# Row maxima in half tiles, the output bias row early, and other queue orders in a fused cross-attention and block-quantised FFN kernel

**Profiler page.** The page is one execution under the profiler, slowest core; times in us unless marked ns, Lnnn a source line. Parts: engine busy times, 40 slices in busy tenths (PEclk is TensorE's granted clock), DMA queues, the critical chain, the costliest instruction groups (busy, mean ns, idle before and its releaser), DMA issues.

```text
span 78.5 us, 1645 instructions; the slowest of 8 cores (77.7 to 78.5 us)
## 1 busy us (share of the span) xinstructions
PE 58.1 (74%) x477; PEld 39.2 (50%) x477; DVE 43.1 (55%) x104; ACT 32.8 (42%) x70; POOL 40.8 (52%) x78
## 2 busy tenths in 40 slices
PE   0999980883996945599997799383929976994960
PEld 0334660851764622469864696273816323663840
DVE  2021497189944494700024483915587997999340
ACT  4100005344044550440047022269598784994710
POOL 5775456900697990730029999990067060775000
PEclk9999999999559999955999999999999999999998
DMA  0879989476000000000000000000000000001222
GB/s 0 135 106 299 240 203 364 98 238 263 17 0 0 0 0 0 0 0 8 0 4 0 0 0 0 0 0 0 8 0 0 0 0 0 4 0 62 68 76 69
DMA packets 2408, 4.44 MB, mean 57 GB/s; under 512 B 468, under 2 KB 1376, under 8 KB 2272
## 3 DMA queue, kind: packets, MB, share of 16 engines
q1 hardware_dynamic: 2088, 4.20, 19.5%
q10 hardware_dynamic: 312, 0.14, 1.0%
HBM read 3.81 MB, written 0.52 MB: 55 GB/s over the span
## 4 chain that ended last, share of the span: by engine, by line
PE 47%; DVE 18%; issue 15%; POOL 9%; ACT 6%; DVEq 1%; POOLq 0%; ACTq 0%
PE ps L413 10%; PE ps L445 5%; PE ps L498 4%; POOL wp_nat L353 3%; PE ps L531 3%; PE ps L513 3%; PE ps L580 3%; DVE h_mag L947 2%; PE ps L675 2%; ACT hid L830 2%; PE ps L688 2%; DVE neg_max L979 2%; POOL x_in L324 2%; DVE xq L1044 2%; PE ps L453 2%
## 5 line engine op out<-in xcount | busy, mean ns | idle before, releaser
L413 PE MATMUL ps<-idle 128*128 128x512 bf16 x24 | 7.5, 486 | 1.9 <-DVE idle L1112 1.9
L229 POOL TENSOR_TENSOR hq<-hid,h_mag 128x768 bf16<-128x768 f32 (+1 forms) x4 | 5.5, 1372 | 6.2 <-DVE h_mag L951 6.2
L270 POOL TENSOR_TENSOR rstd<-mv,neg_half 128x1 f32<-128x1 f32 (+1 forms) x6 | 3.6, 603 | 7.1 <-DVE mv L1015 4.1
L445 PE MATMUL ps<-xnT,wqT 128*128 128x256 f32 x16 | 5.1, 462 | 2.8 <-ACT xnT L788 2.5
L353 POOL TENSOR_TENSOR wf_nat<-wf_nat,w_mag 128x512 f32<-128x512 f32 x4 | 4.2, 1046 | 4.8 <-DVE w_mag L951 4.8
L806 ACT ACTIVATE prob<-ps 128x512 f32<-128x512 f32 x10 | 5.4, 597 | 2.8 <-PE ps L498 2.8
L324 POOL TENSOR_TENSOR x_in<-x_in,out_row 128x256 f32<-128x256 f32 x4 | 2.8, 728 | 6.7 <-ACT out_row L810 6.7
L991 DVE RECIPROCAL rsum<-ps 128x128 f32<-128x128 f32 x2 | 1.9, 958 | 7.8 <-PE ps L540 7.8
L413 PEld LDWEIGHTS ps<-idle 128*128 128x128 bf16 x24 | 2.8, 121 | 6.0 <-issue 4.6
L580 PE MATMUL ps<-woT,attnT 128*128 128x256 f32 x16 | 3.9, 388 | 2.2 <-DVE attnT L998 2.2
L985 DVE TENSOR_REDUCE neg_max<-ps 128x8 bf16<-128x616 f32 x4 | 3.2, 796 | 4.2 <-PE ps L453 4.2
(11 more groups left out here) (135 smaller groups left out, 148.4 us busy)
## 6 DMA issues: line engine op xcount, KB each, us to landing
wf_nat<-w_fc SPq DMA_DIRECT2D x2, 512.0 KB, 9.9
wp_nat<-w_proj SPq DMA_DIRECT2D x1, 1024.0 KB, 6.3
out<-y SPq DMA_DIRECT2D x4, 128.0 KB, 1.9
x_in<-x SPq DMA_DIRECT2D x2, 128.0 KB, 4.4
wkT<-wk SPq DMA_DIRECT2D x1, 256.0 KB, 6.4
wqT<-wq SPq DMA_DIRECT2D x1, 256.0 KB, 6.9
x_in<-x SPq DMA_DIRECT2D x1, 256.0 KB, 7.1
wvT<-wv SPq DMA_DIRECT2D x1, 256.0 KB, 9.6
```

The lines of the kernel that those rows point to most:

```text
L229: return engine.tensor_tensor(hq[:, t, cols].rearrange("p (b k) -> p b k", k=BLK), hid[:, t, cols].rearrange("p (b k) -> p b k", k=BLK), h ...
L413: mm(ps[:, PV0, :], idle[:, 0:P], idle[:, :], start=True, stop=True)
L445: i = mm(ps[:, Q0 + n, 0:HALF], wqT[:, k, n * P:(n + 1) * P], xnT[:, k, half(u)], start=(k == 0), stop=(k == KC - 1))
```

**Timings so far.**

| what | us |
|---|---|
| median of 2 runs (81.65 to 81.71) | 81.68 |
| the profiled execution's own time | 80.03 |
| its span, slowest core (all cores 77.7 to 78.5) | 78.5 |
| busy in it: PE / DVE / ACT / POOL | 58.1 / 43.1 / 32.8 / 40.8 |
| transposes of the first half's maxima start (L481) | 23.78 |
| transposes of the second half's maxima start (L481) | 31.64 |
| first output projection starts (L580) / first residual (L1003) | 43.69 / 44.97 |
| second reciprocal of sums starts (L991), 0.96 long | 50.12 |
| its spreading product starts (L554), 1.13 long | 51.23 |
| normalise of tile 2 starts (L998) | 53.72 |
| projections of tiles 2 and 3 start (L580), 1.96 for both | 54.29 |
| first FFN product starts (L626) | 58.74 |

**Task.**

```python
x = x + xattn(layernorm(x), ctx)           # 16 heads of 16, 77 keys, D = 256
x = x + ffn(layernorm(x))
# xattn: Q, K, V = linear(...); weights = softmax(Q K^T / 4); attn = weights V; attn @ Wo.T + bo
# ffn:
def block_quant(v, m_bits=3, bk=32):       # along the last dimension
    amax = max(|v|) over each block of 32
    scale = exp2(floor(log2(max(amax, 2**-126))) - m_bits)
    return round(v / scale) * scale
h = block_quant(x) @ block_quant(w_fc).T + b_fc          # 256 -> 1024
h = gelu(h)
return block_quant(h) @ block_quant(w_proj).T + b_proj   # 1024 -> 256
```

**Modification.** Maxima of all four tiles are taken in halves of two banks, in banks 2 and 4 for the first two tiles and in bank 0 for the others. On VectorE the four reductions of tiles 0 and 1 stand ahead of the first weight block maximum, and rest_keys moves from ScalarE to VectorE. out_bias moves ahead of the second half of the maxima, into bank 6, its copy behind exponential 3, and the four bias_x ahead of all round_weights on GpSimd; the last round_weights stands ahead of root2(0), and root2/root_power of tile 1 ahead of round_x(0). The main fills' products are issued ahead of the rest fills'. weight_transpose, xq_transpose, weight_copy and gelu_table are issued earlier, and VectorE's second reciprocal later. The arithmetic stays: eight weight quarters with two passes each, and plain transposes.

```diff
-FILL_BANK = [2, 3, 4, 5, 7, 2, 3, 4, 5, 1]
+FILL_BANK = [2, 3, 4, 5, 7, 2, 3, 4, 5, 2]
+MAX_BANK = [2, 4, 2, 4, 0, 0, 0, 0]
# GpSimd
             folds()
+            bias_x(0)
+            bias_x(1)
+            bias_x(2)
+            bias_x(3)
             round_weights(0, 0)
...
             round_weights(1, 0)
-            bias_x(0)
-            bias_x(1)
             round_weights(1, 2)
-            bias_x(2)
-            bias_x(3)
             round_weights(1, 1)
+            round_weights(1, 3)
             root2(0)
             root_power(0)
-            round_weights(1, 3)
             root2(1)
+            root_power(1)
             round_x(0)
-            root_power(1)
+            round_x(1)
# TensorE, functions
+            def max_scores(t, part):
+                s = 2 * t + part
+                if s == 0:
+                    pe.wait_ge(s_xTc, 2)
+                    for n in range(G):
+                        pe.wait_ge(s_qb[n], 1)
+                elif s == 1:
+                    pe.wait_ge(s_krest, G)
+                elif s < 4:
+                    pe.wait_ge(s_mx, s - 1)
+                elif s == 4:
+                    for n in range(G):
+                        pe.wait_ge(s_qb[n], 2)
+                        pe.wait_ge(s_qc[n], 2)
+                else:
+                    pe.wait_ge(s_mx, s)
+                max_products(t, range(2 * part, 2 * part + 2), MAX_BANK[s])
...
+            def main_values(u):
+                pe.wait_ge(s_exp, MAIN_FILLS[u][-1] + 1)
+                if u:
+                    pe.wait_ge(s_att, 1)
+                else:
+                    pe.wait_ge(s_vm, 2)
+                    pe.wait_ge(s_obc, 1)
...
+            def main_sums(u):
+                if u:
+                    pe.wait_ge(s_attn, 2)
+                else:
+                    pe.wait_ge(s_exp, REST_FILL[0] + 1)
+                    pe.wait_ge(s_sums, 3 * WAYS)
...
+            def rest_sums(u):
...
+            def rest_values_out(u):
# TensorE, the order from the first maxima on, after the change
+            max_scores(0, 0)
+            max_scores(0, 1)
             q_project(1, 0)
+            max_scores(1, 0)
+            max_scores(1, 1)
             q_project(1, 1)
             values_inputs()
             values_main()
             max_transpose(0)
+            values_rest()
+            max_scores(2, 0)
             scores_main(0)
+            max_scores(2, 1)
+            out_bias()
+            max_scores(3, 0)
             scores_rest(0)
+            main_values(0)
+            max_scores(3, 1)
+            main_sums(0)
             max_transpose(1)
+            rest_sums(0)
             scores_main(1)
+            rest_values_out(0)
             scores_rest(1)
             spread_reciprocals(0)
+            weight_transpose(0, 0)
+            main_values(1)
             wo_project(0)
             wo_project(1)
+            weight_transpose(0, 1)
+            main_sums(1)
+            rest_sums(1)
+            rest_values_out(1)
+            weight_transpose(1, 0)
             spread_reciprocals(1)
+            weight_transpose(1, 1)
+            xq_transpose(0)
             wo_project(2)
+            xq_transpose(1)
             wo_project(3)
             ffn1(0, 0)
# ScalarE
             for x in range(4):
                 exp(x)
+            out_bias_copy()
+            exp(4)
             max_copy(1)
...
             exp(9)
+            gelu_table()
+            weight_copy(0, 0)
             ln2_centre(0)
+            weight_copy(0, 1)
+            ln2_centre(1)
             ln2_divide(0)
-            ln2_centre(1)
             ln2_divide(1)
             attended_copy(1)
...
# VectorE
+            maxima(0, 0)
+            maxima(0, 1)
+            maxima(1, 0)
+            maxima(1, 1)
             weight_block_max(0, 0)
...
+            ln2_block_max(1)
             ln2_scale(0)
             ln2_magnitudes(0)
-            reciprocal_sums(1)
-            ln2_block_max(1)
             ln2_scale(1)
             ln2_magnitudes(1)
+            reciprocal_sums(1)
             normalise(2)
```

More of the change, by code:

```diff
@@ L383, in _ @@
             round_weights(1, 0)
-            bias_x(0)
-            bias_x(1)
             round_weights(1, 2)
-            bias_x(2)
-            bias_x(3)
             round_weights(1, 1)
+            round_weights(1, 3)
             root2(0)
             root_power(0)
-            round_weights(1, 3)
             root2(1)
+            root_power(1)
             round_x(0)
-            root_power(1)
+            round_x(1)
             root2(2)
             root_power(2)
-            round_x(1)
             root2(3)
@@ L455, in max_products @@
                 i.then_inc(s_ms, 1)
-            def max_scores(t):
-                if t == 0:
+            def max_scores(t, part):
+                s = 2 * t + part
+                if s == 0:
                     pe.wait_ge(s_xTc, 2)
[L461 to L472, removed]
+                    for n in range(G):
[5 more added lines that the diff above has]
+                elif s == 4:
                     for n in range(G):
@@ L475, in max_scores_part @@
                         pe.wait_ge(s_qc[n], 2)
-                max_products(t, range(2 * part, 2 * part + 2), Q0)
+                else:
+                    pe.wait_ge(s_mx, s)
+                max_products(t, range(2 * part, 2 * part + 2), MAX_BANK[s])
             def max_transpose(u):
-                pe.wait_ge(s_mx, 6 if u else 2)
+                pe.wait_ge(s_mx, 8 if u else 4)
                 for n in range(2):
@@ L504, in scores_rest @@
                 if u:
-                    pe.wait_ge(s_mTc, 2)
-                    pe.wait_ge(s_mx, 6)
+                    pe.wait_ge(s_exp, MAIN_FILLS[1][0] + 1)
                 else:
@@ L519, in way @@
                 return prob[:, x, v % G, (v // G) * P:(v // G + 1) * P]
-            def attend_rest(u):
-                x = REST_FILL[u]
-                pe.wait_ge(s_exp, x + 1)
+            def main_values(u):
[5 more added lines that the diff above has]
+                    pe.wait_ge(s_obc, 1)
+                for g in range(G):
+                    for j, x in enumerate(MAIN_FILLS[u]):
+                        mm(ps[j * BLK:(j + 1) * BLK, PV0, g * HALF:(g + 1) * HALF], v_main[:, GP * g + j, :], prob[:, x, g, :],
+                           start=(g == 0), stop=False, skip_group_check=True)
+            def main_sums(u):
                 if u:
@@ L527, in attend_rest @@
                 else:
+                    pe.wait_ge(s_exp, REST_FILL[0] + 1)
                     pe.wait_ge(s_sums, 3 * WAYS)
[L529 to L537, removed]
                 for v in range(WAYS):
                     for j, x in enumerate(MAIN_FILLS[u]):
-                        i = mm(ps[j * BLK:(j + 1) * BLK, PV0 + 1, 0:P], sum_main[:, v, :, :, :].rearrange("p r w i -> p (r w i)"), way(u, x, v),
-                               start=False, stop=(v == WAYS - 1), skip_group_check=True)
+                        mm(ps[j * BLK:(j + 1) * BLK, PV0 + 1, 0:P], sum_main[:, v, :, :, :].rearrange("p r w i -> p (r w i)"), way(u, x, v),
+                           start=(v == 0), stop=False, skip_group_check=True)
+            def rest_sums(u):
+                x = REST_FILL[u]
+                pe.wait_ge(s_exp, x + 1)
+                for v in range(WAYS):
+                    i = mm(ps[:, PV0 + 1, 0:P], sum_rest[:, v, :, :, :, :].rearrange("p j r w i -> p (j r w i)"), way(u, x, v), start=False, stop=(v == WAYS - 1), skip_group_check=True)
                 i.then_inc(s_sum, 1)
+            def rest_values_out(u):
                 for g in range(G):
-                    for j, x in enumerate(MAIN_FILLS[u]):
-                        i = mm(ps[j * BLK:(j + 1) * BLK, PV0, g * HALF:(g + 1) * HALF], v_main[:, GP * g + j, :], prob[:, x, g, :],
-                               start=False, stop=True, skip_group_check=True)
+                    i = mm(ps[:, PV0, g * HALF:(g + 1) * HALF], v_rest[:, g, :, :].rearrange("p h d -> p (h d)"), prob[:, REST_FILL[u], g, :], start=False, stop=True, skip_group_check=True)
                 i.then_inc(s_pv, 1)
@@ L561, in out_bias @@
                 pe.wait_ge(s_bv, 1)
-                pe.wait_ge(s_mTc, 2)
-                mm(ps[:, Q0, 0:D], ones[:, :], b_rows[:, BO_AT:BO_AT + D], start=True, stop=False)
+                pe.wait_ge(s_vm, 2)
+                mm(ps[:, PV0, 0:D], ones[:, :], b_rows[:, BO_AT:BO_AT + D], start=True, stop=False)
                 for n in range(G):
-                    i = mm(ps[:, Q0, 0:D], bv_cols[:, n, :], woT[:, n, :], start=False, stop=(n == G - 1))
+                    i = mm(ps[:, PV0, 0:D], bv_cols[:, n, :], woT[:, n, :], start=False, stop=(n == G - 1))
                 i.then_inc(s_ob, 1)
@@ L571, in wo_project @@
                     pe.wait_ge(s_mTc, 2)
-                    pe.wait_ge(s_obc, 1)
                 elif t == 1:
-                    pe.wait_ge(s_exp, REST_FILL[1] + 1)
+                    pass
```

(126 more changed lines are left out.)

**Outcome.** Change in run time: -4.7%.

The changed kernel takes 77.51 us (median of 11 runs, 77.18 to 77.75) against 81.66 us (10 runs, 80.58 to 81.78) of the kernel before in the same session: 4.15 us less, ratio 0.9532 with a 95% interval of 0.949 to 0.9574. The forecast, 79.9 us and at least 77.8, was too slow. The experiments were measured in two other sessions, in which the kernel before took 81.58 and 81.65 us.

The account below looks back on a forecast made before the run. The prediction took GpSimd's queue, idle before out_row and then ahead of the second inverse root, to bound the middle. It summed 2.5 us gained less about 1, with some chance that the clock holds, to 79.9 us, range 77.8 to 81.9.

Parts of the forecast that it names:

- What bounds the kernel: Middle of the kernel: GpSimd's queue, idle 6.67 us before out_row, holds the second inverse root and normalise until 53.7.
- how much the first stretch gives: First stretch: first transposes of maxima 1.5 to 2.5 us earlier, through no wait behind a weight block maximum and halves.
- 2.5 us gained less about 1: Whole kernel: 1.5 us at normalise and perhaps 1 at VectorE's gaps, less 1 to 2 if the clock falls.
- the chance that the clock holds: TensorE's nearly idle stretch, about 43 to 51 us: some unnumbered chance that the granted clock does not fall.
- Little of that arrives: Behind out_row, copied near 26.5: all weight quarters now follow it, so GpSimd reaches the roots near 47.5, not 48.0.
- normalise of tile 2: Behind the roots: second root powered near 49.2, not 53.1; normalise starts near 52.2 after reciprocal and product, 1.5 us gained.
- The first residual: Middle of the kernel: 5 to 7 us earlier, as out_bias and the sums leave its path.
- The clock behind the hole: TensorE nearly idle about 43 to 51 us: a clock fall would double the spreading product and third projection, costing 1 to 2 us.
- VectorE's gaps: End of the kernel: first FFN product gains 3 to 4 us, filling these gaps for perhaps 1 us more.

**Why the prediction was wrong.**

**The main cause of the gain is the first stretch, before 20 us.** It consists of the maxima in halves ahead of the weight block maximum, of rest_keys (the small copy of the last 13 keys) moved from ScalarE to VectorE, and of a wait and some idle products dropped on TensorE. Done alone on the kernel before, it took 81.58 us to 77.67; the whole change took 81.66 to 77.51. Put back as before in the changed kernel, it cost 5.25 us (82.76). Everything else in the change together is worth nothing like that: +1.2 us on the old stretch (82.76 against 81.58), 0.2 us less on the new one, which is within the spread of the runs.

**What bounds the kernel: right.** The forecast said that GpSimd's queue, which begins to work in earnest when out_row is there, sets the middle. Two passes more on GpSimd, for nobody and 2.03 us together, made the kernel 2.19 us slower (79.70 against 77.51). In the changed kernel's trace the copy of out_row ends at 23.83 and the second root power at 46.43, 22.6 us of which 2.8 are bias additions and 17.6 weight quarters. The forecast had 22.7 (26.5 to 49.2).

**The step that failed: how much the first stretch gives.** The forecast put the first transposes of the maxima 1.5 to 2.5 us earlier, and so out_row at 26.5 us. Core by core they came 2.9 to 4.8 us earlier, median 4.5, and out_row ended at 23.83. That is 2.7 us of error at the head of a queue that passes it on whole, and the time missed by 2.4 (79.9 forecast, 77.51 measured). The clean measure is the distance from VectorE's statistics of the last half of x to these transposes: 11.5 to 12.9 us before, 7.9 to 8.1 after. What the forecast named (no weight block maximum ahead, and halves) was sized about right (1.5 to 2.5 us forecast; 1.2 measured, and 0.6 from the order of calls behind it). The step failed by two terms that it put at nothing:

- *rest_keys.* The chain of the kernel before had k_rest on ScalarE at 12.72 us and the first copy of transposed x behind it at 13.15, while TensorE's transposes had started at 10.44 and took 0.60. The forecast did not name it; the copy itself is small (0.53 us busy). As a wait in ScalarE's queue it held the first x copy by some 2.2 us: 2.71 us from the start of the transposes to the copy, where the changed kernel has 0.49. With rest_keys alone back on ScalarE the changed kernel took 79.59 us, 2.1 more, and the distance was 9.7 us, 1.6 more, on seven of eight cores.
- *The clock in the stretch itself.* In the kernel before VectorE's whole-tile reduction held the banks of the next maxima, and TensorE mostly waited between 18 and 20 us. Windows and timeline of its slowest core:

```profile
18.00:19.00 1.00, 0.34 (x2) 0.00 (x0) 1.00 (x2) 0.56 (x2) 0.00 (x0) 1.00 0.81 344
19.00:20.00 1.00, 0.27 (x8) 0.15 (x8) 0.90 (x4) 0.28 (x1) 0.00 (x0) 0.94 0.08 33
20.00:21.00 1.00, 1.00 (x6) 0.84 (x3) 1.00 (x2) 0.00 (x0) 0.76 (x1) 0.50 0.02 8
```

```profile
17.24 1.10 PE L445 MATMUL ps<-xnT,wqT 128*128 128x256 f32 x4 [0.27 <-issue]
...
19.73 0.36 PE L453 MATMUL ps<-kb_bf,q_bf 32*128 32x154 bf16 x8 [1.39 <-DVE neg_max L979]
...
20.02 2.07 PE L445 MATMUL ps<-xnT,wqT 128*128 128x256 f32 x4
```

The granted clock was 0.50, its 1.2 GHz level, from 20 to 23 us, and a query product of four matmuls took 2.07 us where 1.10 stood earlier. The clock fell so on seven of the eight cores, and there the distance was 11.9 to 12.9 us; on core 0, where it stayed at 1.00, 11.5. In the changed kernel it stayed at 1.00 on all eight. With the whole first stretch put back in the changed kernel (82.76 us) the distance was 10.9 us on the two cores that kept the clock and 12.5 to 12.6 on the six others, against 9.7 with rest_keys alone put back. So of the 5.25 us in time, 3.2 are the halves, their place and the dropped wait and fills together with the clock (82.76 against 79.59); on a core, the first three give 1.2 us and the clock up to 1.6 more. The transposes gain another 0.6 us from the calls behind the first stretch: they now stand ahead of the first maxima of tile 2 (8.5 to 8.7 us with the first stretch alone, 7.9 to 8.1 with all of the change). How the 1.2 us divide was not tried.

A part of the miss lies outside the traces. Trace to trace the change is worth 2.6 us (80.03 to 77.40), median to median 4.15 (81.66 to 77.51): the kernel before also had cores with a mean clock of 0.932 that took 80.0 to 80.2 us, against 78.5 us at 0.953 for the slowest core traced, while the slowest cores of the changed kernel all lie between 75.5 and 76.1. Of such a core of the kernel before there is no trace, so where it loses the time stays open. The forecast's own terms, 2.5 us gained less about 1, give 80.2 us from 81.68; the 79.9 took another 0.3 off for the chance that the clock holds.

**"Little of that arrives": wrong.** It was argued that the weight quarters behind out_row would swallow the earlier first stretch. But out_row itself is a product of that stretch; whatever brings it forward brings the whole queue forward. What the new order does swallow is the early out_row: the quarters of w_fc used to start at 20.2 us, independent of it, and now start at 27.1. With the four bias additions back between later quarters the changed kernel took 74.56 us, so their early place costs 2.95 us. Against the first stretch alone (77.67 us) the other parts of the change would bring 3.1 us, and the early additions give 2.95 of them back: that is why all of the change beyond its first stretch is worth next to nothing (0.2 us). How much of the 3.1 us is the clock was not separated: with the first stretch alone the slowest core stood at 0.50 and 0.56 from 28 to 36 us, and the changed kernel keeps 1.00 there. That a part is given back behind out_row was forecast, and this held; that the first stretch's gain would be lost there was not so: normalise of tile 2 came 3.2 us earlier (53.72 to 50.50), and 1.5 were forecast. The first residual came 9.4 us earlier (44.97 to 35.62; 5 to 7 were forecast), and its root then waited for GpSimd until 44.68.

**The clock behind the hole: right.** The forecast feared a fall after TensorE's idling from 43 to 51 us, worth 1 to 2 us. TensorE was busy 0.61 us of 40 to 44 and 0.00 of 44 to 48, and the clock of 44 to 52 was 0.50; the spreading product took 2.04 us. With idle products in the hole the clock was 1.00 there, the product took 1.13 us and the kernel 76.48 us, 1.0 less. From the reciprocal to the last addition to y the slowest core was 2.0 us faster (23.8 against 25.9), the upper end of the forecast; about half a microsecond of that is lost in time that lies outside the slowest core's span, and no trace shows why. The Trainium skill says in "TensorE: Matmul & The Clock Gate", section "What's actually happening", that throttled is the default state and that activity releases it. The trace agrees: the idle products do nothing but be active, and with them the clock was 1.00 where it was 0.50.

**One term found nothing.** VectorE's gaps were to give another 1 us at the end, out of a first FFN product 3 to 4 us earlier. The first products with w_fc did come 4.3 us earlier (58.95 to 54.63), but normalise of tile 2 came 3.2 us earlier and the last addition to y 2.8: nothing was added behind normalise. In between, the third projection took 2.02 us at the low clock; how the rest of the end divides was not tried.

The Trainium skill ("Perfetto Trace Analysis", section "Identifying the Most-Contended Engine") advises to optimise the engine with the highest occupancy first, and to judge TensorE's headroom by its weight loads and not its matmuls. Here VectorE is busy 59% of the span, GpSimd 54%, and TensorE 52% by weight loads (77% by matmuls). This case shows the limit of a mean over the span: GpSimd does not come first by it, and yet 2.03 us more of work there cost 2.19 us, while 62 more products on TensorE made the kernel 1.0 us faster.

**What to carry to other kernels.**

A small instruction that waits in an engine's queue costs its wait and not its busy time: look in the list of waits for a short copy with a long wait (here k_rest, 0.53 us busy, 10.4 us waited), and at what stands behind it in the same queue. When a late stage is one engine's unbroken queue, find the value that opens it and sum up everything upstream of that value, for each microsecond won there can arrive whole (here 3.6 us at out_row and 3.6 at the second root power); then check whether work that does not need the value can go ahead of it. A hole that this leaves on TensorE can cost again behind it, by a lowered clock (here 2.0 us from the reciprocal to the last addition).

**What the runs showed of the hardware that was not expected.**

- Cores of one execution differ in whether the clock falls. In the kernel before, the first transposes of maxima started between 22.09 and 23.78 us over the eight cores. Core 0, whose clock was 1.00 from 18 to 24 us, was at 22.09; core 7, at 0.50 from 20 to 23 us, was at 23.78. From the last statistics of x to the transposes these are 11.5 and 12.9 us. A denser first stretch removes that spread: 7.9 to 8.1 us on all eight cores.
- Filling TensorE's hole did not make its neighbours slower: GpSimd's passes stayed at 1.05 us and the reciprocal at 0.96.
- Halving a reduction costs little: 1.43 us for 1232 elements per partition, 0.80 for 616 as a single one, and 1.50 for a pair in a row.
